# A two-layer attention and mixture-of-experts kernel: squares and half the low rests moved into the next slot, the gate's product ahead of the scan, routing factors and statistics later

### What does this kernel compute?

```python
x = x + 0.5 * ffn(layernorm(x))      # 8 LoRA experts (rank 16), top 2: silu(h1) * h3, then w2 and a2/b2
x = x + attn(layernorm(x), ...)      # see below
x = x + 0.5 * ffn(layernorm(x))
# attn:
h = layernorm(x, ln1); v = h @ Wv + bv; o = sigmoid(h @ Wo + bo)
log_f = log_sigmoid(h @ Wf + bf); log_i = log_sigmoid(h @ Wi + bi)
scores = exp(log_i^T + cumsum(log_f) - cumsum(log_f)^T), causal, each row divided by its sum
x = x + o * (scores @ v)
m = layernorm(x, ln2) @ W1 + b1; m = square(where(m > 0, m, 0.01 * m)); x = x + m @ W2 + b2
```

### Which lines change?

- ScalarE: all three squares of the middle product stood at the end of the slot; now square 0 stays and squares 1 and 2 come after `silu(2)` of the next slot.
- VectorE: `iv` is computed before the scan of `den`, and releases its reader by itself; the third leaky op (`a_leaky(2)`) comes after the scans and `first_values`; `r_factors` moves from the slot's start to behind `act(4)`; `f_stats` moves behind `act(5)` and `f_add`; the first mask product (`ua`) no longer waits for the mask difference.
- GpSimd: of the four rests per item, the two of `ud` move to the start of the next slot; `f_scale` comes after the mask difference and the second low sum; the one-time rests of `sum_weights_low` move ahead of the first totals.
- TensorE: its order is unchanged; the indices of its waits follow the new order of the rests.

```diff
--- before.py
+++ after.py
@@ -411,11 +411,11 @@
                     if e == 0:
                         mm3(b[:, :], cut(base), ts[p], True, False)
                         if k == 1:
-                            pe.wait_ge(*u_low(g, 2 * i + 1))
+                            pe.wait_ge(*u_low(g, i + 1))
                         mm3(b[:, :], cut(lora), uas[p][i], False, True).then_inc(ready.sem, 1)
                     else:
                         if k == 3:
-                            pe.wait_ge(*u_low(g, 2 * i + 2))
+                            pe.wait_ge(*u_low(g, i + 3))
                         mm3(b[:, :], cut(lora), uds[p][i], False, True, skip_group_check=True).then_inc(ready.sem, 1)
 
                 def value(js):
@@ -1004,8 +1004,7 @@
                     act.wait_ge(*mo_ready(n - 1))
                     af(msq[j][:, :], bank[BV][:, :], ACT.Identity, bias=bm1[:, j:j + 1]).then_inc(m_saved.sem, 1)
 
-                def a_square(j):
-                    n = s.a_up
+                def a_square(n, j):
                     if n is None:
                         return
                     act.wait_ge(*m_leaky(n, j + 1))
@@ -1056,6 +1055,8 @@
                 sums_high(l, 3)
                 a_T()
                 silu(2)
+                a_square(s.a_down, 1)
+                a_square(s.a_down, 2)
                 sum_weights()
                 a_mid_norm()
                 silu(3)
@@ -1090,9 +1091,7 @@
                 f_norm()
                 a_norm(1)
                 sums_high(g, 2)
-                a_square(0)
-                a_square(1)
-                a_square(2)
+                a_square(s.a_up, 0)
                 if s.m >= MAINS:
                     r_norm(s.r_stat)
 
@@ -1313,9 +1312,10 @@
                         return
                     p = q % 2
                     dve.wait_ge(*u_ready(q, i + 1))
-                    dve.wait_ge(*mdiff_ready(q))
+                    dve.wait_ge(*maskT_saved(q, 1))
                     dve.wait_ge(*u_low(q - 1))
                     v.tensor_tensor(ua[i][:, :], u_bank(q, i)[:, :], mT0[:, :], ALU.mult).then_inc(u_masked.sem, 1)
+                    dve.wait_ge(*mdiff_ready(q))
                     v.tensor_tensor(ud[i][:, :], u_bank(q, i)[:, :], mdT[p][:, :], ALU.mult).then_inc(u_masked.sem, 1)
 
                 def split_low(some):
@@ -1409,12 +1409,11 @@
                     dve.wait_ge(*gates_ready(n))
                     dve.wait_ge(*den_ready(n - 1))
                     dve.wait_ge(*oa_ready(n - 1))
-                    v.tensor_tensor_scan(den[:, :], gf[:, :], gi[:, :], 0.0, ALU.mult, ALU.add)
-                    v.scalar_tensor_tensor(iv[:, :], bank[BSIDE][:, :], vecs[:, 4:5], gi[:, :], ALU.add, ALU.mult).then_inc(scan_steps.sem, 2)
-                    dve.wait_ge(*scan_steps(n, 2))
+                    v.scalar_tensor_tensor(iv[:, :], bank[BSIDE][:, :], vecs[:, 4:5], gi[:, :], ALU.add, ALU.mult).then_inc(scan_steps.sem, 1)
+                    v.tensor_tensor_scan(den[:, :], gf[:, :], gi[:, :], 0.0, ALU.mult, ALU.add).then_inc(scan_steps.sem, 1)
+                    dve.wait_ge(*scan_steps(n, 1))
                     v.tensor_tensor_scan(num[:, :], gf[:, :], iv[:, :], 0.0, ALU.mult, ALU.add).then_inc(scan_steps.sem, 1)
 
-                r_factors(s.r_pre)
                 act(1)
                 split_low(LOW_DVE[:2])
                 top2(0)
@@ -1429,10 +1428,11 @@
                 act(3)
                 r_top1(s.r_sort)
                 act(4)
+                r_factors(s.r_pre)
                 a_add()
-                f_stats()
                 act(5)
                 f_add()
+                f_stats()
                 a_stats()
                 act(6)
                 r_stats(s.r_stat, xf_done, NCH)
@@ -1443,9 +1443,9 @@
                 act(8)
                 a_leaky(1)
                 r_rows(s.r_sort, BSIDE)
-                a_leaky(2)
                 a_scans()
                 first_values()
+                a_leaky(2)
 
             def r_stats(n, updated, first):
                 if n is None:
@@ -1730,12 +1730,13 @@
                     pool.tensor_tensor(out=mdT[q % 2][:, :], in0=mT1[q % 2][:, :], in1=mT0[:, :], op=ALU.subtract
                                        ).then_inc(mdiff_ready.sem, 1)
 
-                def up_low(i):
-                    if q is None:
-                        return
-                    for k, (dst, src) in enumerate(((uas[q % 2][i], ua[i]), (uds[q % 2][i], ud[i]))):
-                        pool.wait_ge(*u_high(q, 2 * i + k + 1))
-                        pool.tensor_tensor(out=dst[1], in0=src[:, :], in1=dst[0].bitcast(F32), op=ALU.subtract).then_inc(u_low.sem, 1)
+                def up_low(n, k, i):
+                    if n is None:
+                        return
+                    dst, src = ((uas, ua), (uds, ud))[k]
+                    pool.wait_ge(*u_high(n, 2 * i + k + 1))
+                    pool.tensor_tensor(out=dst[n % 2][i][1], in0=src[i][:, :], in1=dst[n % 2][i][0].bitcast(F32), op=ALU.subtract
+                                       ).then_inc(u_low.sem, 1)
 
                 def a_scale():
                     n = s.a_stat
@@ -1775,24 +1776,26 @@
                     pool.tensor_tensor(out=oaT[:, :], in0=num[:, :], in1=go[:, :], op=ALU.mult).then_inc(oa_ready.sem, 1)
 
                 sums_low(l, 3)
+                up_low(g, 1, 0)
                 low()
+                up_low(g, 1, 1)
                 if s.m <= MAINS:
                     r_scatter(lane(s.m - 12, NCH))
                 values()
                 a_sum()
                 a_mid_scale()
+                sum_weights_low()
                 total(0)
                 total(1)
-                sum_weights_low()
                 sums_low(g, 0)
-                f_scale()
                 mask_diff()
                 sums_low(g, 1)
+                f_scale()
                 a_scale()
                 r_scale(s.r_stat)
-                up_low(0)
+                up_low(q, 0, 0)
                 total(2)
-                up_low(1)
+                up_low(q, 0, 1)
                 total(3)
                 sums_low(g, 2)
                 a_product()
```

### What did one profiled run look like?

One profiled execution on the slowest core, in us unless ns is written; L12 is line 12 of the kernel. 1 busy time (PEld: TensorE's weight loads), 2 busy tenths in 40 slices (PEclk: granted clock), 3 DMA queues, 4 the chain that ended last, 5 costly groups with the idle time before them and its releaser, 6 DMA issues. The chain is left out here.

```text
span 1055.1 us, 16018 instructions
## 1 busy us (share of the span) xinstructions
PE 957.4 (91%) x4557; PEld 699.1 (66%) x4557; DVE 737.4 (70%) x2076; ACT 551.0 (52%) x1179; POOL 608.6 (58%) x567
## 2 busy tenths in 40 slices
PE   3799998999999999999898999889997999889994
PEld 2577767667676676666676766468873667648783
DVE  4778888899888898888787887535442676644452
ACT  4544664575846658555454543134543677524452
POOL 4667867767766577565765876614451254433443
PEclk8999999999999999999898999999999999999998
DMA  5790000000000000000000002136634000015651
GB/s 167 301 398 1 1 1 0 2 0 1 1 1 1 1 1 1 1 1 1 11 1 11 12 1 66 55 113 195 181 116 141 1 22 19 22 45 176 194 175 34
DMA packets 42903, 65.15 MB, mean 62 GB/s; under 512 B 7153, under 2 KB 25121, under 8 KB 40640
## 3 DMA queue, kind: packets, MB, share of 16 engines
q1 hardware_dynamic: 37824, 55.59, 16.1%
q0 software_dynamic: 4992, 8.54, 2.5%
HBM read 37.20 MB, written 28.74 MB: 62 GB/s over the span
## 5 line engine op out<-in xcount | busy, mean ns | idle before, releaser
L374 PE MATMUL bank<-split 128*128 128x512 f32 x544 | 254.3, 467 | 18.5 <-POOL split L1700 10.7
L376 PE MATMUL bank<-split 128*128 128x512 f32 x544 | 216.7, 398 | 0.0
L375 PE MATMUL bank<-split 128*128 128x512 f32 x544 | 216.1, 397 | 0.0
L887 ACT ACTIVATE sil<-bank 128x512 f32<-128x512 f32 x128 | 75.8, 593 | 163.5 <-PE bank L376 163.4
L374 PEld LDWEIGHTS bank<-split 128*128 128x128 f32 x544 | 104.4, 192 | 56.1 <-issue 16.2
L1262 DVE TENSOR_TENSOR act<-bank,sil 128x512 f32<-128x512 f32 x128 | 87.8, 686 | 55.0 <-PE bank L376 28.7
L375 PEld LDWEIGHTS bank<-split 128*128 128x128 f32 x544 | 104.9, 193 | 30.0 <-issue 14.9
L1266 DVE TENSOR_TENSOR act<-act,wT 128x512 f32<-128x512 f32 x128 | 119.2, 931 | 4.4
L376 PEld LDWEIGHTS bank<-split 128*128 128x128 f32 x544 | 104.2, 192 | 24.0
L1694 POOL TENSOR_TENSOR act<-act 128x512 f32<-128x512 f32 x64 | 93.4, 1460 | 36.3 <-DVE act L1266 36.2
L1700 POOL TENSOR_TENSOR split<-act,split 128x512 fp32r<-128x512 f32 x64 | 93.8, 1468 | 13.8 <-ACT split L956 13.5
(11 more groups left out here) (292 smaller groups left out, 1978.7 us busy)
## 6 DMA issues: line engine op xcount, KB each, us to landing
e<-e_dram SPq DMA_DIRECT2D x92, 256.0 KB, 3.1
rows_in<-yw SPq DMA_DIRECT2D x17, 1056.0 KB, 17.8
xin<-rows_in SPq DMA_DIRECT2D x46, 132.0 KB, 3.1
x<-rows_out SPq DMA_DIRECT2D x8, 256.0 KB, 5.2
rows_in<-yw,slot_i POOLq DMA_INDIRECT x64, 2.3
rows_out<-ob,ids POOLq DMA_INDIRECT x46, 2.3
out<-ob,ids POOLq DMA_INDIRECT x46, 2.3
act<-b_dram SPq DMA_DIRECT2D x2, 256.0 KB, 3.4
```

Of the source, the lines that this page charges most:

```text
L374: mm(dst, w[0], m[0], start=start, stop=False, **more)
L375: mm(dst, w[0], m[1], start=False, stop=False, **more)
L376: return mm(dst, w[1], m[0], start=False, stop=stop, **more)
L887: af(sil[(k - 1) % 2][:, :], bank[BH1[STEPS[k - 1][0] % 2]][:, :], ACT.Silu).then_inc(silu_done.sem, 1)
```

### How fast was the old version?

| | |
|---|---|
| time, median of 3 | 1058.91 us (1058.65 to 1059.82) |
| the profiled execution's own time | 1056.79 us |
| its span in the profile | 1055.1 us |
| mean granted clock of TensorE | 0.982 |
| busy: TensorE (PE) | 957.4 us, 91% |
| busy: VectorE (DVE) | 737.4 us, 70% |
| busy: GpSimd (POOL) | 608.6 us, 58% |
| busy: ScalarE (ACT) | 551.0 us, 52% |
| PE busy, 200 to 400 us | 192.89 of 200 us |
| PE busy, 400 to 600 us | 187.55 of 200 us, clock 0.96 |

### Did it help?

New time over old: 0.9764, so faster.

| | before | changed |
|---|---|---|
| time, median | 1058.78 us | 1033.87 us (1031.5 to 1034.54) |
| ratio of the two | | 0.9764, 95% interval 0.9741 to 0.9788 |
| the profiled execution's own time | 1056.79 us | 1034.54 us |
| its span | 1055.1 us | 1032.8 us |
| mean granted clock of TensorE | 0.982 | 0.991 |

The change takes off 24.9 us, more than the forecast 15 and 1.1 us beyond the range. The work of the engines is almost what it was; what went is time in which TensorE waited or ran at the lower clock.

A forecast was written before the change was run, and what follows sets the result against it. TensorE was taken to bound the kernel where the change acts; gains of 6, 12 and 4 us summed to 22 us at best, two thirds kept as 15 us, giving 1044 us, range 1035 to 1055.

The forecast's parts named there:

- The wait for iv would vanish, 6 us: Slot end on VectorE: iv ready some 4 us sooner against TensorE waits of at most 1.6 us; -6 us.
- ScalarE's two 3 us waits with their clock, 12 us: Squares 1 and 2 behind the next silu and split: both TensorE waits and the lower clock after them go; -12 us.
- GpSimd's two moved rests, 4 us: GpSimd loses two low rests ahead of its last sums, taking half of TensorE's 7.4 us of waits; -4 us.
- The routing factors leave the front of VectorE's slot, which is small: Start of VectorE's slot: moving the routing factors away was called small and given no figure.
- the discount: Waits may return elsewhere in the filled slot, VectorE and GpSimd slowing each other at its start; two thirds kept, -15 us.
- The sum before the discount, 22 us: All gains for TensorE added together, at best: -22 us.
- The way to slower: Moved rests and later statistics too late for TensorE's third product: 1.5 us in 15 slots, +22 us, 1070 us; slower 0.06.

### Why the prediction named the right sign and too small a gain

**The main cause.** The change takes off 24.9 us (1058.8 to 1033.9) because chains of three engines that feed TensorE in the same slot, and that hid behind one another, were shortened in one go: GpSimd's rests, ScalarE's squares, and VectorE's list with the routing factors, which cost most once the other two are moved. With only the factors put back into the changed kernel it took 1049.9 us against 1033.9, 16 us more; with only GpSimd's rests put back, 1046.1 us, 12 us more; with only the squares and the third leaky op put back, 1036.5; with only the order of `iv` and the scan put back, 1032.5, no loss. The last two lie within the noise. The costs overlap: done alone on the kernel before (about 1060 us), the rests gave 9.7 us, the squares with the leaky op 5.4, the factors 0.3, and rests with squares together 5.1.

**The wait for iv would vanish, 6 us, since a leaky op and the scan now come after it: it vanished, but those moves did not bring the 6 us.** The prediction read 6.6 us of waits for `iv` as time to be had by VectorE's order alone. With only the squares and the leaky op moved on the kernel before, these waits were gone too, and the nine slots up to 415 us were not shorter (355.9 us against 354.9), since TensorE now stood waiting for 1.1 to 1.4 us, later in the slot, for GpSimd's rest of the sums. With the rests alone the `iv` waits fell to 1.0 us without any change to VectorE's order, because the scan in front of `iv` took 1.21 us instead of 2.31 once GpSimd's list was shorter, and the nine slots took 348.3 us, as in the changed kernel (348.4). With the order of `iv` and the scan put back in the changed kernel nothing was lost.

**ScalarE's two 3 us waits with their clock, 12 us: too large.** The mechanism is right: in the kernel before the third square waited 3.08 us for its leaky op, the clock then was 0.55 and 0.59 for 8 us, and both went. But with the squares and the leaky op back in the changed kernel the waits were 2.0 us each, the four slots 5.4 us longer and the median 2.7 us higher, and moved alone on the kernel before they took 7.0 us off the four slots and 5.4 off the median. The squares and the leaky op were never tried apart.

**GpSimd's two moved rests, 4 us: too small by a factor of two to three.** They were worth 12.2 us in the changed kernel and 9.7 us alone. This term was half of the waits that the trace booked on GpSimd, 7.4 us. The wait that the rests caused in five more slots was hidden behind the one for `iv`. With the rests back, TensorE waited 14.2 us in 12 places for the sums' rest.

**"The routing factors leave the front of VectorE's slot, which is small": this is the step that failed.** It put at nothing a term that measured 16 us: with the factors alone put back in front, the changed kernel took 1049.9 us, and its four slots with routing 181.8 us instead of 162.2 (the kernel before: 177.6). The prediction did see that GpSimd and VectorE now meet at the slot's start, and booked it as a third of the gain lost everywhere, 7 us. With the factors in front the meeting costs this: beside the moved rests and another rest of GpSimd the six ops of the factors take 3.8 us, where they had taken 1.0 us at 511 us in the kernel before; the third leaky op, moved to the same place, takes 1.4 us more; and TensorE waits for VectorE six times in the four slots, 14.1 us in all, part of it followed by a clock of 0.50. Moving the factors behind the fourth product takes them out of that meeting, so the loss that the discount stood for did not come. The sum before the discount, 22 us, was close to 24.9 by luck: its terms for `iv` and for ScalarE were too large, the one for GpSimd too small, and the factors were missing.

**Terms that the prediction lacked.** The start of the kernel gained 3.4 us (with the statistics and their scale put back, 1.6 us of this went again), and the part behind the four routing slots gave 3.1 us back in the profiled executions: new waits of 1.2 us for GpSimd's `r` and 1.2 us for VectorE's sum stand between 580 and 625 us, while those for GpSimd's rest became shorter, and the clock was 0.93 and 0.65 in the two 4 us stretches from 631 us on, where the kernel before had 1.00 at the same place of its list.

**The way to slower** that the prediction named, rests that come too late for TensorE's third product, was not seen: the changed kernel has no wait of TensorE for one of these rests behind the one that ends at 25.8 us.

### What carries over to other kernels?

Where several engines feed the same stretch of an engine's list, the profile shows the wait for the one that is needed first or comes last, and that wait can hide another: here 1.3 us for `iv` hid 1.1 us for a rest that was needed later in the slot. Before a wait is taken as a gain, look in the timeline when each other input of the next few instructions was ready, and take as the gain only what is left after the waits that then appear. And an op moved to another place is charged for what already stands there: move the small ops out of the way together with the large one, and judge the moves together, since alone one of them can measure as zero.

### What did the runs show of the hardware?

With the routing factors put back in front, three of VectorE's six ops of 4 elements per partition took 1.25 us beside GpSimd ops over 512 elements, and each of the three ended within 0.05 us of the GpSimd op's end; with no GpSimd op beside them, from 511.3 us on in the kernel before, the second and third of these took 0.16 and 0.15 us. The other three of the six took 0.15 or 0.16 us in both places. The two leaky ops at the slot's end took 3.46 us for both beside GpSimd, and one took 0.69 us at 403 us, where GpSimd worked on 8 elements per partition (both in the kernel before). The Trainium skill, page "SBUF — State Buffer", section "SBUF: two separate sides", says that VectorE and GpSimd share one port pair as an exclusive lock, held for the whole instruction by whichever came first; on VectorE's side this holds for an op in a two-port mode, or with two SBUF inputs against a GpSimd op that reads SBUF. The trace agrees for the two held ops with two SBUF inputs, 1.25 us each. The third held op, 1.26 us, has one SBUF input (`yw` from `mv_r`); whether it ran in a two-port mode the trace does not show.

A wait of 1.15 us of TensorE, which ended at 415.2 us, was followed by a lower clock (0.62 for the 4 us from 416 us on in the kernel with the rests as before), while waits of the same length in earlier slots, at 239 and 283 us, and one of 1.44 us at 327 us were not. In the kernel before, a wait of 2.3 us that ended at 656.9 us was not followed by a lower clock either.
